# Causal attention: the order of diagonal and full key tiles within a group

### Which function is being tuned?

```python
q = _rms(heads(wq), qn_w)          # 16 heads of 8 channels, T = 2048
k = _rms(heads(wk), kn_w)
v = heads(wv)
scores = jnp.einsum('bhqd,bhkd->bhqk', q, k) * HD ** (-0.5)
causal = jnp.tril(jnp.ones((T, T), bool))
scores = jnp.where(causal[None, None], scores, -jnp.inf)
attn = jax.nn.softmax(scores, axis=-1)
ao = jnp.einsum('bhqk,bhkd->bhqd', attn, v)
```

### What does the change do?

A position `i` in a group no longer is the key tile itself. In blocks 1 to 3, positions 0, 2, 4 and 6 take the four diagonal tiles, positions 1, 3, 5 and 7 the full tiles 0 to 3, and the positions from 8 on the other full tiles. Block 0, which has diagonal tiles alone, keeps its order. The work tied to positions stays at the same positions; in VectorE's program the mask of a unit stands before the `copy_sums` of that unit, as before.

```diff
-        def first_query(qc, kt):
-
-            return max(0, kt * P - qc * CH)
+        def key_tile(qc, i):
+
+            if qc == 0:
+                return i
+            if i < 8:
+                return i // 2 if i % 2 else 4 * qc + i // 2
+            return i - 4
+
+        def first_query(qc, tile):
+
+            return max(0, tile * P - qc * CH)
...
             def mask(n):
...
-                at = (kt - 4 * qc) * P
+                at = first_query(qc, key_tile(qc, kt))
...
-                if kt >= 4 * qc:
+                if key_tile(qc, kt) >= 4 * qc:
                     mask(n)
...
             for n, (qc, g, kt) in enumerate(units):
-                q0 = first_query(qc, kt)
+                q0 = first_query(qc, key_tile(qc, kt))
...
-                q0 = first_query(qc, kt)
+                tile = key_tile(qc, kt)
+                q0 = first_query(qc, tile)
...
-                    i = pe.matmul(ps[...], k_stack[kt // 4][rows, slot, kt % 4 * P:kt % 4 * P + P],
+                    i = pe.matmul(ps[...], k_stack[tile // 4][rows, slot, tile % 4 * P:tile % 4 * P + P],
...
-                if kt >= 4 * qc:
+                tile = key_tile(qc, kt)
+                if tile >= 4 * qc:
                     masked += 2
                     pe.wait_ge(sem("probs_masked"), masked)
...
-                if g == 0 and kt == 4 * qc:
+                if g == 0 and kt == 0:
                     pe.wait_ge(sem("slot_read"), SLOTS_OF * (qc + 1))
...
-                    i = pe.matmul(ps[...], vp[kt // 4][:, kt % 4, at:at + VW],
+                    i = pe.matmul(ps[...], vp[tile // 4][:, tile % 4, at:at + VW],
```

More of the change, by code:

```diff
@@ L1252, in scores @@
                     rows = slice(HB * j, HB * j + KSTK)
-                    i = pe.matmul(ps[:, at + j * CH + q0:at + (j + 1) * CH], k_stack[kt // 4][rows, slot, kt % 4 * P:kt % 4 * P + P],
+                    i = pe.matmul(ps[:, at + j * CH + q0:at + (j + 1) * CH], k_stack[tile // 4][rows, slot, tile % 4 * P:tile % 4 * P + P],
                                   q_stack[qc][rows, slot, q0:CH], start=True, stop=True)
@@ L1277, in attend_tensor @@
                     at = (HD + 1) * (GH * g + hh)
-                    i = pe.matmul(ps[32 * hh:32 * hh + VW, ACC_BANK * 512 + q0:(ACC_BANK + 1) * 512], vp[kt // 4][:, kt % 4, at:at + VW],
+                    i = pe.matmul(ps[32 * hh:32 * hh + VW, ACC_BANK * 512 + q0:(ACC_BANK + 1) * 512], vp[tile // 4][:, tile % 4, at:at + VW],
                                   probs[:, (2 * n + hh // 2) % 4, hh % 2, q0:CH],
```

### Where does the old version spend its time?

One profiled execution on the slowest core, in us unless ns is written; L12 is line 12 of the kernel. 1 busy time (PEld: TensorE's weight loads), 2 busy tenths in 40 slices (PEclk: granted clock), 3 DMA queues, 4 the chain that ended last, 5 costly groups with the idle time before them and its releaser, 6 DMA issues. The chain is left out here.

```text
span 1103.4 us, 17885 instructions
## 1 busy us (share of the span) xinstructions
PE 819.6 (74%) x6411; PEld 397.1 (36%) x6411; DVE 805.8 (73%) x2595; ACT 692.1 (63%) x1039; POOL 278.7 (25%) x199
## 2 busy tenths in 40 slices
PE   2764677686786688889999998999778767761566
PEld 1311232232333122221222224665556545551445
DVE  6799999998997754452323324444699999999797
ACT  7584545647665478888999994322567676560452
POOL 3035957656683000000000000000144344000000
PEclk7886998989989799998999999999889887775887
DMA  3000000000003531203100000000000000000001
GB/s 116 0 1 0 0 1 0 0 1 0 1 28 62 107 89 49 43 1 71 20 1 1 1 1 1 1 1 2 1 2 2 2 2 3 2 2 0 2 0 39
DMA packets 14286, 18.17 MB, mean 16 GB/s; under 512 B 1136, under 2 KB 13040, under 8 KB 13936
## 3 DMA queue, kind: packets, MB, share of 16 engines
q1 hardware_dynamic: 14192, 16.97, 6.8%
HBM read 12.47 MB, written 4.49 MB: 15 GB/s over the span
## 5 line engine op out<-in xcount | busy, mean ns | idle before, releaser
L1216 ACT ACTIVATE arena<-ps 128x1024 f32<-128x1024 f32 (+3 forms) x320 | 262.3, 920 | 48.6 <-PE ps L1278 32.3
L771 POOL TENSOR_TENSOR arena<-arena 128x1024 f32<-128x1024 f32 x64 | 152.0, 2375 | 80.8 <-DVE arena L459 57.5
L459 DVE TENSOR_TENSOR_SCAN arena<-ps,arena 128x512 f32<-128x512 f32 x128 | 155.0, 1252 | 5.8 <-ACT ps L550 5.4
L715 PE MATMUL ps<-arena,pack 128*128 128x512 f32 x256 | 130.1, 632 | 2.5 <-DVE arena L466 2.5
L1253 PE MATMUL ps<-arena 51*128 51x512 bf16 (+3 forms) x576 | 93.7, 364 | 24.1 <-ACT arena L1216 20.4
L550 ACT ACTIVATE ps<-arena 128x512 f32<-128x512 f32 x128 | 86.7, 689 | 35.4 <-DVE arena L459 34.9
L702 PE MATMUL ps<-arena 96*128 96x512 bf16 x128 | 43.0, 419 | 88.3 <-DVE arena L466 76.7
L1062 DVE TENSOR_TENSOR arena<-arena 128x256 f32<-128x256 f32 x128 | 51.6, 423 | 74.5 <-ACT arena L1216 73.1
L1278 PE MATMUL ps<-arena 128*32 128x512 f32 (+3 forms) x768 | 87.0, 525 | 5.0 <-DVE arena L1062 4.0
L536 ACT ACTIVATE arena<-ps 128x512 f32<-128x512 f32 x64 | 38.2, 597 | 75.8 <-PE ps L702 75.7
L270 POOL TENSOR_SCALAR ms<-ms 128x4 f32<-128x4 f32 x12 | 2.9, 240 | 318.7 <-DVE hn L306 304.0
(11 more groups left out here) (330 smaller groups left out, 1641.2 us busy)
## 6 DMA issues: line engine op xcount, KB each, us to landing
arena<-k_parts_dram SPq DMA_DIRECT2D x48, 64.0 KB
arena<-q_parts_dram SPq DMA_DIRECT2D x36, 64.0 KB
pack<-in_pack_dram SPq DMA_DIRECT2D x1, 1600.0 KB, 16.5
q_parts_dram<-pack SPq DMA_DIRECT2D x4, 384.0 KB, 2.6
k_parts_dram<-pack SPq DMA_DIRECT2D x4, 384.0 KB, 3.4
pack<-in_pack_dram SPq DMA_DIRECT2D x1, 1238.5 KB, 5.5
out_dram<-x SPq DMA_DIRECT2D x4, 256.0 KB, 2.3
pack<-in_pack_dram SPq DMA_DIRECT2D x1, 833.5 KB, 4.5
```

The source lines that it names most:

```text
L459: v.tensor_tensor_scan(states[:, it % 2, hf, :], bank(DECAY_BANK + hf), inflow[:, it % 2, hf * TC:(hf + 1) * TC], first, ALU.mult, ALU.add ...
L715: i = pe.matmul(bank(SUM_BANK + hf), ident, read[:, it % 2, hf * TC:(hf + 1) * TC], start=False, stop=n == NST - 1)
L771: g.tensor_tensor(inflow[:, it % 2, :].rearrange("p (a t) -> p a t", a=2), du[:, :, c * TC:(c + 1) * TC], b_wide[:, it % 2, :].unsqueeze(1 ...
L1216: s.activation(probs[:, k % 4, :, q0:CH], b[:, :, q0:CH], ACT.Exp, scale=HD ** -0.5)\
```

### How fast was the old version?

| | before |
|---|---|
| median of 3 runs | 1105.44 us (1105.27 to 1107.43) |
| the profiled execution, its own time | 1105.0 us |
| its span in the trace | 1103.4 us |
| TensorE busy | 819.6 us (74%) |
| VectorE busy | 805.8 us (73%) |
| ScalarE busy | 692.1 us (63%) |
| the attention's exps (L1216), x320 | 262.3 us busy, 48.6 us idle before them |
| value products (L1278), both forms | 155.8 us busy |
| masks (L1062), x128 | 51.6 us busy |

### What did the forecast say?

ScalarE was taken to bound the kernel where the change acts. Waits of 1.9 us replace 0.82 us, 1.1 us more per group; 12 groups make 13 us, plus 2 us for turns and projections: 1120 us, range 1108 to 1131.

### What happened to the run time?

The kernel now needs 0.76% more time.

The changed kernel takes 1116.09 us (median of 4 runs, 1114.53 to 1117.74), the kernel before 1106.43 us beside it (4 runs): 9.7 us slower, ratio 1.0076, 95% interval 1.0048 to 1.0103. The prediction said 1120 us and 1108 to 1131 us.

The account below looks back on a forecast made before the run.

Parts of the forecast that it names:

- What bounds the stretch: Blocks 2 and 3: ScalarE's exps bound, 1.83 us per full unit, waiting only at a group's end; TensorE has little slack.
- The waits at short units: After full tiles followed by 384, 256 and 128-wide diagonal units, ScalarE stands 0.1, 0.4 and 0.75 us: 1.25 us per group.
- The group's opening: First tile now masked, copy of last sums behind its masks: 2.5 us against the next unit's 1.83 us, 0.65 us wait.
- The waits of the old order: At a group's end ScalarE waits 0.30 and 0.52 us; the change takes this 0.82 us per group away.
- the 2 us added for tied work: TensorE's turns and projections between tiles 1 and 5 now fall into the tight stretch: 2 us added.

### Why was the prediction right, and where it missed?

**The main cause.** The new order puts short diagonal units between full ones, and the probabilities have room for two units only, so ScalarE waits for the value product of the full unit two places back, with only the short unit to do meanwhile. In a group of block 3 this makes waits of 0.58 and 1.01 us, beside 0.56 us at the group's opening: 2.15 us in all, against 0.97 us in the old order (0.52, 0.30, 0.10 us and shorter gaps); the group became 1.06 us longer. Room for three units in the changed kernel ended these waits for value products and brought it from 1116.09 to 1103.21 us; leaving the masks out left the 0.58 and 1.01 us as they were.

**What stays open.** Room for two units explains where the changed kernel waits, but not the whole distance between the orders. The same room in the old order brought 1107.68 to 1099.78 us, so the medians came from 9.7 to 3.4 us apart, the latter uncertain by about 3 us. In block 3, at a granted clock of 1.00 throughout, the distance did not fall: 4.4 us with room for two units, 4.5 us with room for three. There the changed order waited for scores instead (4.9 us, the old order 1.5 us). TensorE makes scores and value products in one program order, and no run changed that order; whether it is what keeps the distance is not shown.

The Trainium skill (Perfetto Trace Analysis, Optimization Strategy) says that the same gap repeating on the engine that should be saturated can mean too few buffers for the next tile. The trace agrees: a wait of 0.83 to 1.01 us before the fourth full unit recurs in all eight groups of blocks 2 and 3, and with a third unit of room it was 0.23 or 0.24 us in all eight, ended by scores.

**What bounds the stretch (right).** The forecast held that ScalarE's exps, 1.83 us per full unit, bound blocks 2 and 3. The loss inside the attention is new idle time of ScalarE: 48.6 to 57.5 us before the exps, with their busy time unchanged within 1 us. (The row of 28 exps behind the 1.83 us holds two 384-wide ones; the full ones alone give 1.84 us.) That ScalarE waits only at the end of a group nearly held in block 3, but not in block 2. There it stood 10.0 us before the exps in the old order, and 7.8 us of that in its first two groups.

**The waits at short units (right in mechanism, small in size).** Forecast were 0.1, 0.4 and 0.75 us behind the full tiles that a 384, a 256 and a 128-wide unit follow. Measured were 0, 0.58 and 1.01 us. The first is covered by the wait at the opening just before it; with the masks left out it appeared, as 0.16 us. A full unit's product was taken as done 1.5 us after its exps; it was 1.6 us (602.8 to 604.40). The rest is that a 256 and a 128-wide unit last 1.0 and 0.6 us, not the 1.1 and 0.75 us assumed.

**The group's opening (right).** Forecast was 0.65 us, because the first tile is masked and the copy of the sums stands behind its masks. Measured was 0.56 us. With the masks of blocks 1 to 3 left out this wait went, 0.16 us stood one unit later, and the kernel took 1107.42 us; 0.40 us net is what the masks do there. The waits of 0.59 and 1.01 us were the same to 0.01 us without masks, which rules out the masks' latency as their cause.

**The waits of the old order (the step that missed).** The forecast took 1.9 us of new waits less 0.82 us of old ones in each of 12 groups, 13 us, and added 2 us for turns and projections that would fall into the tight stretch. The 0.82 us was read at one boundary of block 3. It was too small even there (0.97 us), and so were the new waits (2.15 us, not 1.9): that block 3 lost 1.1 us per group as forecast is in part luck, two misses of one direction. In blocks 1 and 2 the old order waited far more, in good part because there the turns and projections, tied to positions 3 to 10, already fell among its diagonal tiles. ScalarE's timeline of the kernel before, from the third group of block 1 into the fourth (five rows, four waits):

```profile
439.86 2.43 ACT L1216 ACTIVATE arena<-ps 128x1024 f32<-128x1024 f32 x3
442.58 0.60 ACT L1216 ACTIVATE arena<-ps 128x512 f32<-128x512 f32 x1 [0.30 <-PE ps L1278]
443.70 0.60 ACT L1216 ACTIVATE arena<-ps 128x512 f32<-128x512 f32 x1 [0.52 <-PE ps L1253]
444.62 0.66 ACT L1216 ACTIVATE arena<-ps 128x256 f32<-128x256 f32 x2 [0.33 <-PE ps L1278]
446.19 1.94 ACT L1216 ACTIVATE arena<-ps 128x1024 f32<-128x1024 f32 x2 [0.91 <-PE ps L1278]
```

Here the old order waits 2.06 us where the new one has three waits of 2.16 us together, and the third group even became shorter, 15.12 to 14.67 us. In the first group of block 2 3.5 us of its 4.7 us of waits stood before diagonal tiles, at positions 9 to 11; in the second 1.7 us came at a granted clock of 0.50. These two groups took 53.4 us before and 53.2 us after; the last two grew from 42.2 to 44.1 us. So the change cost 1.8 us in block 1, 1.7 in block 2 and 4.4 in block 3, where 1.1 us per group would be 4.4 us in each, and nothing shows the 2 us added for tied work. That is why blocks 1 to 3 lost 7.8 us and not 15; the other 1.9 us of the kernel's 9.7 are not located.

**The clock.** In block 3 it had no part: the granted clock is 1.00 in both traces. In blocks 1 and 2 it blurs the single groups. The first group of block 1 took 15.38 us before and 17.17 us after, and only the latter held a stretch at 0.50. Over the three blocks the time at 0.50 is about 10 us in both. Of 25 runs of the kernel before, 15 had the mean clocks of the changed kernel's four (0.881 to 0.891); they took 1104.6 to 1111.5 us, all less than its 1114.5 to 1117.7 us. So the loss is not one of the clock.

### What carries over to other kernels?

When a bounding engine runs ahead by a fixed number of units, count the room in time and not in units: a short unit between long ones leaves that engine only its own length to hide the long unit's consumer, while short units in a row paid for it mostly once, at their end. More room ends the waits for that consumer, and the next producer can take their place: with a third unit ScalarE waited for scores. A saving per group must be read in several groups, in those above all where other tied work falls on the same places. Before moving a masked tile, look at what stands ahead of its mask in VectorE's program.

### What did the runs show that was not expected?

Putting the full tile of each pair first and the diagonal one second, which was meant to save 0.56 us per group, made the kernel 14.5 us slower than the changed one (1130.61 us). The mask of position 7 fell behind 5.7 us of FP4 weight preparation in VectorE's order; TensorE waited 3.77 us for that mask, and ScalarE stood 3.02, 0.89 and 0.76 us in a row. The last two came with a lower clock: after its idle time TensorE was granted 0.50, and a full value product took 1.94 us instead of 1.07. The two groups with this work lasted 34.26 and 34.61 us instead of 29.33.

The third unit of room is worth 7.9 us even in the old order, where a group of block 3 had 0.97 us of waits. They became one of 0.27 us, which scores end and not value products.
